# Attention rows transposed uncentred, with the column means taken out of the attention weights on chip

### Which function is being tuned?

```python
def _layernorm(x, axis=-1, eps=1e-05):
    m = jnp.mean(x, axis=axis, keepdims=True)
    v = jnp.var(x, axis=axis, keepdims=True)
    return (x - m) / jnp.sqrt(v + eps)

x = x + 0.5 * ffn0(_layernorm(x))    # 8 experts of 256, top 2 by sigmoid score + bias, square of relu
x = x + attn0(_layernorm(x))         # 16 heads of 8, rotary on half of each head, one null key and value, causal
x = x + 0.5 * ffn0(_layernorm(x))
x = x + 0.5 * ffn1(_layernorm(x))    # 8 experts of 512, top 2, relu, biases
x = x + attn1(_layernorm(x))         # 16 heads of 8, biases on q, k, v and output, relative position bias, causal
x = x + 0.5 * ffn1(_layernorm(x))

# attn0 begins (attn1: qkv = x @ qkv_w.T + qkv_b)
qs = _heads(x @ wq_sem, sem_hd); ks = _heads(x @ wk_sem, sem_hd)
qg = _heads(x @ wq_geo, geo_hd); kg = _heads(x @ wk_geo, geo_hd)
v = _heads(x @ wv, v_hd)
```

### Which lines change?

In attention stages VectorE no longer subtracts the row mean, and TensorE transposes x itself as soon as x is finished. In the set-up, TensorE multiplies a matrix of 1/128 with each of the two attention weight matrices, into bank 3 of stream 1, which puts every column's mean on all partitions; VectorE subtracts it from the weights ahead of the scaling of the query part. Stream 1's first down projection waits for that. Some waits inside VectorE go by one shared semaphore in place of several. The order strings of all four engines are rewritten; VectorE's has three steps fewer and TensorE's two more.

```diff
@@ TURNS
...
@@ norm_dve
     i.then_inc(s.stats_ready, 1)
+    if STAGES[n].startswith("attn"):
+        return
     yield
     dve.wait_ge(s.stats_ready, n + 1)
@@ norm_pe
     yield
-    pe.wait_ge(s.xn_ready, n + 1)
+    if STAGES[n].startswith("ffn"):
+        pe.wait_ge(s.xn_ready, centred_rows(n))
+        rows = s.norm.xn
+    else:
+        pe.wait_ge(s.x_done, n)
+        rows = s.x
     for t in range(ST):
-        i = nc.tensor.transpose(s.ps[:, 0, t * P:(t + 1) * P], s.norm.xn[:, t, :], g.ident[:, :])
+        i = nc.tensor.transpose(s.ps[:, 0, t * P:(t + 1) * P], rows[:, t, :], g.ident[:, :])
     i.then_inc(s.xT_psum, 1)
@@ ffn_pe, down
         if n == j == 0 and s.number == STREAMS - 1:
 
-            pe.wait_ge(g.curve_step, 3)
+            pe.wait_ge(g.centred, 2)
@@ attn_pool
     if not f.null:
         yield
-        pool.wait_ge(s.xn_ready, n + 1)
+        pool.wait_ge(s.xT_psum, n + 1)
@@ VectorE, prepare
                 yield
-                dve.wait_ge(load_attn, FOR_ATTN)
+                dve.wait_ge(column_means, 1)
+                v.tensor_tensor(a0.wqkv[:, :], a0.wqkv[:, :], far_bank[:, 0:3 * D], ALU.subtract).then_inc(centred, 1)
+                yield
+                dve.wait_ge(column_means, 2)
+                v.tensor_tensor(a1.wqkv[:, :], a1.wqkv[:, :], far_bank[:, 0:3 * D], ALU.subtract).then_inc(centred, 1)
+                dve.wait_ge(centred, 2)
                 v.tensor_scalar(a0.wqkv[:, 0:D], a0.wqkv[:, 0:D], float(HD // 2) ** -0.5, None, ALU.mult)
@@ VectorE, constants
                 v.tensor_copy(g.ident_r[:, :], g.ident[:, :])
+                v.memset(g.averaging[:, :], 1.0 / D)
@@ TensorE, prepare
                 nc.tensor.matmul(far_bank[0:H, P:2 * P], distance[:, :], flip[:, :], start=True, stop=True).then_inc(curve_step, 1)
+                for n, weights in enumerate((a0.wqkv, a1.wqkv)):
+                    yield
+                    if n == 0:
+                        pe.wait_ge(load_attn, FOR_ATTN)
+                        pe.wait_ge(curve_step, 3)
+                    else:
+                        pe.wait_ge(centred, n)
+                    nc.tensor.matmul(far_bank[:, 0:3 * D], g.averaging[:, :], weights[:, :], start=True, stop=True).then_inc(column_means, 1)
```

More of the change, by code:

```diff
@@ L90 @@
     "vector": (
[L91 to L94, removed]
+        "043030303333333330103100023002000032113020020101111111110110110110000001100010000000000011111111111111111111"
@@ L95 @@
+        "000000100101100000100010001001011100111011101011000101001010001100001110100101001010110101111100001110001011"
+        "000110010100000001101011101100111011111101011011110011100110010001010001001001010010111110111110101101111001"
+        "110101"),
     "scalar": (
-        "002222020220200000100000130300031011131101111111011131010000013133111111000000000000000000100111011111110111"
-        "111101101001000010000000100001101110111011111010111000010000010000100001010011010001100101101111011100110000"
@@ L98 @@
-        "111111111111110111100000000000000000000010010111111111110111111111101010000100000001000000101010001001110011"
-        "10010111101111111111111111"),
+        "220020222002000100000002130300101310111013111110111113001300001311111110000000000000030000001111101111110111"
+        "111101101000100010000000100001101111011011111010110100010000010000001010100101010001000110111101011011011000"
+        "111111111111110111100000000000000000000000110111110111111111111111011010000100000001000001011001111111001111"
@@ L100 @@
+        "00101111011011101101011101"),
     "gpsimd": (
-        "001000212110000021221111100200002020022121211221111010100011100010000201020011100101001111111111000001111100"
-        "1000000001010111111111"),
+        "000100221100010022211111100200222002000212111111101210200011100010000202010011010001011111111111000001111100"
+        "1000001101101011011101"),
     "tensor": (
-        "000000000000120000000000001001000001000101110111111111111011111111111111101000010000000010010011100001010011"
@@ L105 @@
[L105 to L109, removed]
+        "000000000000100200000000002001200101010010001111011111101111111111111111111010000100000000100110100100011000"
@@ new lines @@
+        "111000000101101000111100011101110011110111011110110110101001001000100000000001000000100010010001111111100111"
+        "111011101101100000111011111001000000000010000000010010001001001101001110000000100100010001111101011111101111"
+        "111101111100001111111100001111100011111110001100010001001110000110100110010101011110001101110011101101111111"
+        "111010010110000101000000000000001001000100000000100100111011001111111111110111011111001111101111011110110101"
+        "0110101111100011101"),
@@ L129, in scale_later, with centred_rows @@
     return STAGES[n] != "ffn1"
+def centred_rows(n):
+    return sum(kind.startswith("ffn") for kind in STAGES[:n + 1])
 def norm_dve(nc, dve, s, n):
@@ L469 @@
 ATTN_SEMS = ("proj_psum proj_copied rotary_step qkv_ready hi_staged lo_staged slots_clear stage_ready null_prod null_score "
-             "kq_psum kq_copied s1_full s1_read top_ready slot_step slots_ready max_psum q2_ready s2_full s2_biased p_raw "
-             "from_pool pv_done o_copied ob_psum null_in for_pool fin_step rows_biased att_ready aT_psum aT_ready out_psum")
+             "kq_psum kq_copied s1_full s1_read slots_ready max_psum q2_ready s2_full s2_biased p_raw "
+             "from_pool pv_done o_copied ob_psum null_in for_pool rows_biased att_ready aT_psum aT_ready out_psum")
 HALF_HEADS = H // 2
@@ L755, in attn_pool, with attn_dve @@
             v.tensor_tensor(at[:, T:HC], at[:, T:HC], f.bias_k(h, P), ALU.add).then_inc(s.from_pool, 1)
-def attn_dve(nc, dve, s, g, f, n, b):
+def attn_dve(nc, dve, s, g, f, link, n, b):
     w, v = s.attn, nc.vector
@@ L778, in place_maxima @@
             nulls = w.null_s[:, :].rearrange("p (t h) -> p t h", h=H)[:, :, here]
[L779 to L782, removed]
+            link(v.tensor_tensor(w.top[:, :, here], w.top[:, :, here], nulls, ALU.max))
+        link(v.tensor_scalar(at[:, :, :, KQ:KQ + 1], top, -1.0, None, ALU.mult))
         v.scalar_tensor_tensor(out=at[:, :, :, KQ + 1:KQ + 2], in0=top, scalar=-1.0, in1=at[:, :, :, KQ:KQ + 1].bitcast(fp32),
@@ L826, in attn_dve @@
         yield
-        dve.wait_ge(s.top_ready, 2)
         v.tensor_tensor(w.null_d[:, :], w.null_s[:, :], w.top[:, :, :].rearrange("p t h -> p (t h)"), ALU.subtract).then_inc(s.null_in, 1)
@@ L845, in attn_dve @@
         v.tensor_tensor(w.num[:, :, :, :], num, w.nulls[:, :, :, :], ALU.add)
-        v.tensor_tensor(w.den[:, :, :], den, w.null_p[:, :].rearrange("p (t h) -> p t h", h=H), ALU.add).then_inc(s.fin_step, 1)
-        dve.wait_ge(s.fin_step, 1)
+        link(v.tensor_tensor(w.den[:, :, :], den, w.null_p[:, :].rearrange("p (t h) -> p t h", h=H), ALU.add))
         num, den = w.num[:, :, :, :], w.den[:, :, :]
-    v.reciprocal(w.rden[:, :, :], den).then_inc(s.fin_step, 1)
-    dve.wait_ge(s.fin_step, 2 if f.null else 3)
+    link(v.reciprocal(w.rden[:, :, :], den))
     v.tensor_tensor(heads(w.att[:, :, :]), num, w.rden[:, :, :].unsqueeze(3).broadcast_to([P, ST, H, HD]), ALU.mult).then_inc(s.att_ready, 1)
@@ L885, in program @@
         load_const, load_later, load_attn, load_tables = (sem(n) for n in "load_const load_later load_attn load_tables".split())
-        const_ready, b2_step, b2_ready, curve_step, curves_stored, scaled_qkv, stored = (
-            sem(n) for n in "const_ready b2_step b2_ready curve_step curves_stored scaled_qkv stored".split())
+        const_ready, b2_step, b2_ready, column_means, centred, curve_step, curves_stored, scaled_qkv, stored = (
+            sem(n) for n in "const_ready b2_step b2_ready column_means centred curve_step curves_stored scaled_qkv stored".split())
         first = sb("first", [P, sum(FIRST.values())])
@@ L896, in program @@
                   pick=sb("pick", [WR, E], fp32r), lower=view["lower"],
-                  neg_half=view["neg_half"], eps=view["eps"], load_tables=load_tables, const_ready=const_ready, curve_step=curve_step, curves_stored=curves_stored)
+                  neg_half=view["neg_half"], eps=view["eps"], load_tables=load_tables, const_ready=const_ready, centred=centred, averaging=sb("averaging", [P, P]), curves_stored=curves_stored)
         def split_matrices(name, blocks, stack):
@@ L1122, in _ @@
             in_turn("vector", [of_stream(s, dve, lambda s, f, n, c: ffn_dve(nc, dve, s, g, f, links[s.number], n, c),
-                               lambda s, f, n, b: attn_dve(nc, dve, s, g, f, n, b), before) for s in streams]
+                               lambda s, f, n, b: attn_dve(nc, dve, s, g, f, links[s.number], n, b), before) for s in streams]
                     + [prepare(), split_lo(dve, v, f0), constants()])
```

### Where does the old version spend its time?

One profiled execution on the slowest core, in us unless ns is written; L12 is line 12 of the kernel. 1 busy time (PEld: TensorE's weight loads), 2 busy tenths in 40 slices (PEclk: granted clock), 3 DMA queues, 4 the chain that ended last, 5 costly groups with the idle time before them and its releaser, 6 DMA issues.

```text
span 297.8 us, 5928 instructions; the slowest of 8 cores (295.5 to 297.8 us)
## 1 busy us (share of the span) xinstructions
PE 262.1 (88%) x1992; PEld 225.5 (76%) x1992; DVE 216.9 (73%) x776; ACT 195.3 (66%) x397; POOL 146.4 (49%) x189
## 2 busy tenths in 40 slices
PE   2399698878899879989999999978989599999995
PEld 1399588557566669789999999937556388999995
DVE  3799776589734467788878778967986549888672
ACT  2586798675574459588758768418658637689572
POOL 2033087831899406043657996333314406556752
PEclk9999779675555599999999999977556759999998
DMA  7889980000000000000599960000000000000000
GB/s 150 192 168 196 339 142 15 1 1 2 0 3 0 0 2 1 2 0 1 85 136 137 136 77 3 0 0 2 2 0 2 1 0 2 1 2 1 2 19 20
DMA packets 15711, 13.75 MB, mean 46 GB/s; under 512 B 1904, under 2 KB 13632, under 8 KB 15680
## 3 DMA queue, kind: packets, MB, share of 16 engines
q1 hardware_dynamic: 15680, 13.36, 25.6%
HBM read 12.04 MB, written 1.31 MB: 45 GB/s over the span
## 4 chain that ended last, share of the span: by engine, by line
PE 64%; DVE 10%; ACT 6%; SPq 6%; issue 4%; POOL 4%; DMA 4%; DVEq 0%; ACTq 0%; POOLq 0%
PE s_banks L232 7%; PE s_banks L262 6%; PE s_banks L534 6%; PE s_banks L234 6%; PE s_banks L233 6%; PE s_banks L256 6%; PE s_banks L257 6%; DMA ffn_down_raw<-in_down 4%; PE s_banks L590 3%; PE s_banks L541 3%; DVE s_junk L765 2%; PE s_banks L242 2%; SPq L1010 2%; PE s_banks L552 2%; PE s_banks L562 2%
## 5 line engine op out<-in xcount | busy, mean ns | idle before, releaser
L363 POOL TENSOR_TENSOR s_h_lo<-s_h,s_h_hi 128x512 fp32r<-128x512 f32 x56 | 75.5, 1357 | 79.5 <-ACT s_h L345 76.1
L340 ACT ACTIVATE s_h_hi<-s_scaled 128x512 fp32r<-128x512 f32 x96 | 59.7, 630 | 20.4 <-DVE s_scaled L391 12.7
L391 DVE SCALAR_TENSOR_TENSOR s_scaled<-s_banks,b,s_wb 128x256 f32<-128x256 f32 x128 | 54.1, 476 | 11.9 <-PE s_banks L234 11.1
L232 PE MATMUL s_banks<-s_x_hi,ffn_up_hi 128*128 128x256 f32 x192 | 58.6, 305 | 4.7 <-DVE ffn_up_lo L1025 4.1
L233 PE MATMUL s_banks<-s_x_lo,ffn_up_hi 128*128 128x256 f32 x192 | 56.0, 292 | 0.0
L234 PE MATMUL s_banks<-s_x_hi,ffn_up_lo 128*128 128x256 f32 x192 | 56.0, 291 | 0.0
L256 PE MATMUL s_banks<-s_h_hi,ffn_down_hi 128*128 128x256 f32 x192 | 50.6, 287 | 0.0
L257 PE MATMUL s_banks<-s_h_hi,ffn_down_lo 128*128 128x256 f32 x192 | 49.4, 281 | 0.0
L345 ACT ACTIVATE s_h<-s_scaled 128x512 f32<-128x512 f32 x76 | 47.2, 622 | 0.0
L232 PEld LDWEIGHTS s_banks<-s_x_hi,ffn_up_hi 128*128 128x128 f32 x192 | 38.6, 201 | 6.8 <-issue 4.9
L262 PE MATMUL s_banks<-s_h_lo,ffn_down_hi 128*128 128x256 f32 x192 | 39.0, 286 | 3.0 <-DVE s_h_lo L401 2.9
(11 more groups left out here) (162 smaller groups left out, 518.3 us busy)
## 6 DMA issues: line engine op xcount, KB each, us to landing
ffn_up_raw<-in_up SPq DMA_DIRECT2D x4, 512.0 KB, 12.0
ffn_down_raw<-in_down SPq DMA_DIRECT2D x4, 512.0 KB, 12.3
table_k<-curves_dram SPq DMA_DIRECT2D x16, 128.0 KB, 6.9
table_q<-curves_dram SPq DMA_DIRECT2D x16, 128.0 KB, 9.8
ffn_up_raw<-in_up SPq DMA_DIRECT2D x4, 256.0 KB, 7.2
ffn_down_raw<-in_down SPq DMA_DIRECT2D x4, 256.0 KB, 8.2
curves_dram<-s_curves SPq DMA_DIRECT2D x4, 256.0 KB, 14.5
wqkv<-in_wqkv SPq DMA_DIRECT2D x2, 192.0 KB, 3.5
```

The source lines that it names most:

```text
L232: mm(u, f.up_hi[:, k, :], m.x_hi[:, :], start=True, stop=False)
L340: nc.scalar.activation(m.h_hi[:, j % NH, :], m.scaled[:, j % NS, :], rounded).then_inc(s.hi_full, 1)
L363: nc.gpsimd.tensor_tensor(m.h_lo[:, j % NH, :], m.h[:, j % NH, :], m.h_hi[:, j % NH, :].bitcast(fp32), ALU.subtract).then_inc(s.lo_pool, 1)
L391: i = v.scalar_tensor_tensor(out=m.scaled[:, j % NS, k * T:(k + 1) * T], in0=s.ps[:, j % NU, k * T:(k + 1) * T], scalar=f.b1[:, 2 * j + k: ...
```

### How fast was the old version?

| | |
|---|---|
| time, median of 3 runs | 300.55 us (299.3 to 313.36) |
| the profiled execution: its time from first to last instruction (its span), slowest core | 297.8 us (cores: 295.5 to 297.8) |
| the share of the span that each engine is busy | PE 88%, DVE 73%, ACT 66%, POOL 49% |
| matmul-side share of the chain that ended last | PE 64%, DVE 10%, ACT 6%, queue issue 6% |
| mean granted TensorE clock, median of the two dies | 0.850 and 0.859 |

### Did it help?

Run time went up by 2.0%.

The changed kernel takes 305.53 us (304.80 to 305.73, 4 runs), the kernel before in the same call 299.93 us. The ratio is 1.0201 with a 95% interval of 1.0176 to 1.0225: slower by 2.0%, some 6 us, where 298.3 us and at most 304 were forecast.

A forecast was written before the change was run, and what follows sets the result against it. TensorE, busy 88% of the span, was taken to bound the kernel. Minus 2 us for attention entries, plus 0.8 for set-up and minus 1 for rewritten orders gave 298.3 us, 8 times in 10 between 293 and 304.

The forecast's parts named there:

- the attention entries: Four entries to attention, two per stream: about 1.2 us of latency goes at one, one and a half to two count, minus 2 us.
- the set-up: Two added 384-column matmuls on TensorE and two subtractions on VectorE, partly in TensorE's early gaps: charged 0.8 us.
- The step for the orders: Rewritten order strings of the engines, with 36 us of TensorE's span idle: minus 1 us, 4 us of spread either way.
- The expectation that the deviation would be ready in time: At attention entries, statistics run beside transposes and projection (2.66 us), so the deviation should be ready when the projection is read.
- the forecast minus 1.2: Attention entries and set-up together, before the orders: minus 2 us and plus 0.8 us leave minus 1.2 us.
- The rival that was named: Stream 1's first down projection stalls 3 us for centred weights, lower clock, worse orders: 306 us; slower by over 2% given 0.10.

### Why was the prediction wrong?

The forecast was 298.3 us, range 293 to 304, as a sum of minus 2 us for the attention entries, plus 0.8 for the set-up, and minus 1 for the rewritten orders. Measured were 305.53 us, 2.0% above the kernel before (interval 1.8 to 2.2%).

**The main cause is the order of the first stage, not the arithmetic.** VectorE now splits the first weight chunk before it centres stream 0's rows, and ScalarE rounds two chunks before it copies the transposed rows, so the first chain of the kernel waits for a weight load that it doesn't need yet. On the changed kernel's slowest core VectorE stood idle for 5.31 us at this point, and centred at 10.02 us where it had been 4.52. Moving just these steps (ten of VectorE, four of ScalarE) to the new places in the kernel before cost 3.3 us there (1.0109); moving them back in the changed kernel took its ratio from 1.0201 to 1.0114. With the changed arithmetic and the old orders behind the first stage, exchanging the order of the whole first stage put the first update back by 3.15 us and the median core's end by 3.7 us (294.3 to 298.0). In time it took the ratio from 0.9960 to 1.0113, 1.5%; but half of the ten runs behind 0.9960 are left out of it, and with all ten the step is 0.6%. The size in time is therefore open between these two. The two short swaps show that the opening makes up most of the loss; what else in that stage's order costs was not taken apart.

**The rest is the later orders, and it falls on the slowest core.** With the new first stage in both, putting the new orders behind it in place of the old ones cost 0.9%, 2.6 us (1.0113 to 1.0201). The median core hardly moved, 298.0 to 298.55 us as medians over the runs; the slowest ended at 300.4 to 302.8 us with the old later orders and at 303.1 to 304.0 with the new ones. The traces, one of each kernel, point to the clock: in the changed kernel four of eight cores stayed longer at 1.2 GHz in the last attention stage (their last long stretch at 2.4 GHz lasted 47.8 us, about 54 on the others), and the slowest ended 4.8 us behind the median core. Between two cores of one run the price was 6.1 us for 21.0 us more at the low level. The exchange shows that the later orders cost time; that they do it through the clock is read from these traces and not shown by a run of its own. They are not the only source of late cores: with the changed arithmetic and the old orders throughout, five of ten runs had one or two cores at 299.9 to 301.1 us, with a mean clock of 0.835 to 0.841. Why one core comes back to the high clock and its neighbour doesn't, with TensorE busy for 11.30 and 11.44 of 15 us ahead of the fork, no run here shows. The Trainium skill, page "TensorE: Matmul & The Clock Gate", Part 1, has the low clock as the default, which recent activity lifts, and calls the point in time variable from run to run; here it varied between the cores of one run, 240.1 against 251.4 us. The kernel that had the old first stage and the new orders behind it had no run with all cores clear of a mean clock near 0.80, and supports this account only by a hint.

**The step for the orders failed, in sign and in size.** The forecast gave the rewritten orders minus 1 us with 4 us of spread, from TensorE's 36 idle microseconds, without reading the orders. With the same arithmetic, going from the old orders to the new ones took the ratio from 0.9960 to 1.0201, plus 7.2 us; with the five runs that 0.9960 leaves out it is 1.0053 to 1.0201, plus 4.4 us. Either way the sign was wrong and the size beyond the spread, which ended at plus 3. The old arithmetic in the new orders, at 310.56 us and a ratio of 1.0383, shows the cost too. The diff had it in its first characters: VectorE's string went from 0040033333 to 0430303033, and ScalarE's from 0022 to 2200. In the trace of before, the first rounding of a weight chunk stood behind the gate's exponentials, at 7.71 us on core 4, and on core 3 it waited for the load until 9.32. So a string that puts the split first makes the rows wait for the load's landing.

**The attention entries went as described.** About 1.2 us was to go from each, of the 1.37 us from the finished x to the transposes. At stream 1's entry in layer 1 the transposes now begin 0.05 us after the update. Two microseconds were to come off the path; from the first update to the last it was 4.1 us in the median core (259.65 to 255.55, the changed arithmetic in the old orders). Part of that may be the clock, which was at the low level for 79 us there and for 87 before (medians over the cores): at the 0.29 us above, an estimated 2.3 us of the 4.1.

**The expectation that the deviation would be ready in time was off by little.** The chain to VectorE's first read of the projection goes through GpSimd's reciprocal deviation now: it ended 1.92 us after the update, and VectorE read at 2.03.

**The set-up was right in kind and short in size.** It was given 0.8 us and took 1.35, by the first update in the changed arithmetic in old orders (35.8 against 34.45 us). Each column-mean product took 0.81 and 0.91 us, each subtraction 0.54 and 0.55, for which an estimated 0.6 was given. Net, the changed arithmetic in the old orders gave minus 1.2 us by five of ten runs (0.9960, interval 0.9928 to 0.9993), plus 1.6 by the median of all ten, and minus 1.4 in the median core. That the first and the last lie near the forecast minus 1.2 is in part luck: the trace has minus 4.1 and plus 1.35 where minus 2 and plus 0.8 stood.

**The rival that was named is not what happened.** It had stream 1's first down projection wait some 3 us for the centred weights, and 306 us in the end. The time was near, the mechanism wrong: TensorE waited 0.17 us for centred weights on the slowest core and at most 0.33 on any, and the kernel with the means and the gate in the old orders lies within 0.5% of the kernel before. Of its parts only the last two came about: orders that fit the chip worse, and longer stretches at the low clock, on four of eight cores.

### What carries over to other kernels?

When engines run fixed orders, an order is part of the change: read its first steps and ask of each which load it waits for and what stands behind it. A step that waits for a load belongs behind the work whose data are already there, all the more where its landing differs from core to core, since the slowest core is the metric (the first update of stream 0 ended 36.3 to 41.3 us into the changed kernel, 34.0 to 36.0 into the one before). And judge a rewrite by all cores' spans, over several runs: the changed arithmetic in the old orders had a median core 1.4 us better than before and, over all ten of its runs, a time 0.5% worse, by one or two late cores in half of them.

### What did the runs show of the hardware?

The first weight chunk's rounding began from 5.29 to 9.51 us on the eight cores of the changed kernel, though all issue the same loads in the same order; four microseconds of difference, and in two groups, 5.2 to 5.3 and 8.1 to 8.4 us, in the kernel before with its opening steps moved. The Trainium skill, page "DMA: Bandwidth & Descriptors", section "Latency and other measured facts", gives 0.2 us on average and 2 us under high load for an HBM access. The 4.2 us between the cores here are more than that, and no run here separates memory from queue.

Cores with the same instructions ended up to 6.4 us apart, by the landing of that chunk and by the clock. Of the changed kernel's cores the one with the latest first update (core 5, 41.3 us) was not the slowest: it spent the least time at the low clock, 75.7 us, took 255.3 us from there and ended at 299.2. Core 4 spent 96.8 us at the low clock, took 261.4 us and ended at 304.0.
